# Second expert pass of a transformer layer: rows scattered into per-expert regions and results scattered back to token order, in place of two gathers

### Which function is being tuned?

```python
x = x + attn_a(layernorm(x))     # a linear mix, per batch
x = x + ffn(layernorm(x))        # mixture of experts, first pass
x = x + attn_b(layernorm(x))     # softmax attention, 16 heads of 8, 256 keys
x = x + ffn(layernorm(x))        # mixture of experts, second pass, same weights

def ffn(x):                      # 8 experts of 128 -> 512 -> 128, and one shared
    p = softmax(x @ gate_w + gate_b)
    values, indices = top_k(p, 2)
    values = values / (values.sum(-1, keepdims=True) + 1e-9)
    h = gelu(einsum('bsd,edi->bsei', x, ew1) + eb1)
    y = einsum('bsei,eid->bsed', h, ew2) + eb2
    w = (one_hot(indices, 8) * values[..., None]).sum(2)
    return x + mlp(x, sh_w1, sh_b1, sh_w2, sh_b2) + einsum('bse,bsed->bsd', w, y)
```

### What does the change do?

Only the second expert pass and the attention ahead of it change. The attention is unrolled over its 16 batches. While it runs, groups 0 to 2 are normed, transposed, and given logits, masks and ranks; the last group has the same beside the first shared blocks. Ranks within an expert are summed by matmuls into one PSUM tile for three parts (groups 0 and 1, group 2, group 3). GpSimd scatters each token's row twice, once for each of its experts, into a fixed region of that expert in DRAM; the row carries, in 16 more columns, the row number that its result is to have. The queue on SyncE loads blocks from these regions by plain DMA at addresses from registers. GpSimd scatters each routed result to token order, and SyncE loads them in token order.

```diff
+    RW = 2 * D + 2 * E
+    ER = T * P + BR
+    GC = 4
+    NC = T // GC
+    PARTS = ((0, 2 * GT), (2 * GT, GT), (3 * GT, GT))
...
+        region_dram = nc.dram_tensor("rows1", [E * ER + BR, RW], F16, kind="Internal").ap()
+        ytok_dram = nc.dram_tensor("ytok1", [TOPK * T * P, D], F32, kind="Internal").ap()
...
+        POSTS = {7: {6: ("P", 0), 11: ("P", 1)}, 8: {6: ("P", 2), 11: ("P", 3)},
+                 11: {0: ("P", 4), 6: ("P", 5), 11: ("P", 6)}, 12: {0: ("P", 7), 6: ("gate", 7)}, 13: {11: ("rank", 0)},
+                 14: {6: ("P", 8), 8: ("P", 9), 11: ("P", 10), 12: ("P", 11), 15: ("gate", 11)}, 15: {9: ("rank", 1)}}
+        VARS = {5: 0, 9: 1, 13: 2}
...
-            with eng.Fori(0, (NBATCH - 4) // GB) as i:
...
+            for b in range(NBATCH):
...
+                body(b, b % 2, Body(b, at, kinds, last_two(b - 1, before), group, split), output, ahead, project)
...
+            def load_blocks():                       # SyncE
+                sp.wait_ge(Post.table, 1)
+                ends = registers(pad_i, 0, E, E * ER - BR)
+                for x in range(E):
+                    sp.dma_start(block_rows(ends[x]), pads()).then_inc(Post.padded, 16)
...
+                sp.wait_ge(Post.sent, 16 * TOPK * T)
+
+                def fetch(n, v, row):
...
+                    sp.dma_start(erow[:, v, :, :], block_rows(row)).then_inc(Post.load[v], 16)
...
+            def load_results():
+                m = moe[1]
+                for u in range(4):
+                    sp.wait_ge(m.y_out[u], 16 * BT * len(range(u, NBLK, 4)))
+                ys = ytok_dram.rearrange("(k t p) d -> k p t d", k=TOPK, p=P)
+                for f in range(NC):
+                    if f >= 4:
+                        sp.wait_ge(m.last, GC * (f - 3))
+                    for k in range(TOPK):
+                        sp.dma_start(ytok[:, f % 4, k, :, :], ys[k, :, GC * f:GC * (f + 1), :])\
+                            .then_inc(Post.y_in[f % 4], 16)
...
+            def post_send(g):                        # GpSimd
+                pool.wait_ge(Post.lo, g + 1)
+                pool.wait_ge(Post.slot, max(g, 1))
+                for t in range(GT * g, GT * (g + 1)):
+                    for k in range(TOPK):
+                        pool.indirect_dma_start(
+                            region_dram, bass.IndirectOffsetOnAxis(ap=slot_i[:, k, t:t + 1], axis=0),
+                            hl[:, t, :], None).then_inc(Post.sent, 16)
+
+            def send_results():
+                m = moe[1]
+                most = pool.to_reg(TOPK * T * P - 1)
+                for n in range(NBLK):
+                    u = n % 4
+                    pool.wait_ge(m.y, 2 + SA + n + 1)
+                    for t in range(BT):
+                        pool.indirect_dma_start(
+                            ytok_dram, bass.IndirectOffsetOnAxis(ap=didx[:, u, t:t + 1], axis=0),
+                            yst[:, u, t, :], None, bounds_check=most, oob_is_err=False)\
+                            .then_inc(m.y_out[u], 16)
...
-            moe_rows(1)
-            for f in range(NS):
-                if f >= 4:
-                    pool.wait_ge(moe[1].last, 2 * (f - 3))
-                fetch_y(1, f)
+            post_rows(1)
+            post_lo(1)
+            sum_first()
+            post_rows(2)
+            place_first()
+            post_lo(2)
+            for g in range(NG):
+                post_send(g)
+            send_results()
...
+            def post_rank(o, p):                     # TensorE
+                n = PARTS[p][1]
...
+                last = pe.matmul(on, upper16[:, :], chosen_here, start=True, stop=False, skip_group_check=True)
+                for d in range(1, n):
+                    last = pe.matmul(on[:, :, d:n], ones16[:, :], chosen_here[:, :, 0:n - d], start=False,
+                                     stop=p == 0 and d == n - 1, skip_group_check=True)
...
-            norm_turns(2, True)
+                def last_group_beside_shared():
...
+                    up_shared(0)
+                    up_shared(1)
+                    down_shared(0)
+                    up_shared(2)
+                    for b in range(GB * g, NBATCH):
...
+                        post_turn(TB[b % 2], b).then_inc(Post.turned, 1)
...
+                    post_rank(RANK3, 2)
...
-            std(2)                                   # ScalarE
-            norm(2)
...
+                    if s == 3 and body.var is not None:
+                        post_std(body.var)
+                    if (b, s) in ((6, 7), (10, 9), (14, 0)):
+                        post_hi((6, 10, 14).index(b))
...
+                    if body.post(s, "P"):
+                        name = body.posts[s]
+                        _, o = attn_full(body, name)
+                        post_copy(o.bitcast(F16), name[1])
+                        if name[1] not in (0, 8):
+                            post_gate(o, name[1] - 1)
...
-            norm(2)                                  # VectorE
+                    if (b, s) in ((12, 8), (15, 2)):
+                        dve.wait_ge(Post.gate, 2 * GB if b == 12 else 3 * GB)
+                        Route.first(b // 15, part_of(glog, b // 15))
...
+                    last_group_beside_shared()
+                    Route.weights(0, 1)
+                    scattered()
+                    for n in range(SA, NS):
+                        result_shared(n)
+                    Route.weights(2, 2)
+                    for f in range(NC):
+                        if f == 0:
+                            dve.wait_ge(m.y, 2 + NBLK + NS)
+                        combine_loaded(f)
```

More of the change, by code:

```diff
@@ L149, in build @@
         slotb = sb("slotb", [P, E, T], F32)
-        e8 = [sb(f"e8_{i}", [P, E], F32) for i in range(4)]
+        e8 = [sb(f"e8_{i}", [P, E], F32) for i in range(5)]
         slot = sb("slot", [P, TOPK, T], F32)
@@ L260, in build @@
             xT = sem("n_xT")
+        class Post:
+            merge = sem("p_merge")
+            var = sem("p_var")
+            std = sem("p_std")
+            rstd = sem("p_rstd")
+            norm = sem("p_norm")
+            hi = sem("p_hi")
+            lo = sem("p_lo")
+            added = sem("p_added")
+            turned = sem("p_turned")
+            xT = sem("p_xT")
+            logits = sem("p_logits")
+            gate = sem("p_gate")
+            shifted = sem("p_shifted")
+            exp = sem("p_exp")
+            mask = sem("p_mask")
+            rank = sem("p_rank")
+            ranked = sem("p_ranked")
+            slot = sem("p_slot")
+            step = sem("p_step")
+            summed = sem("p_summed")
+            table = sem("p_table")
+            padded = sem("p_padded")
+            sent = sem("p_sent")
+            load = [sem(f"p_load{v}") for v in range(4)]
+            didx = sem("p_didx")
+            y_in = [sem(f"p_y_in{v}") for v in range(4)]
         class Mix:
@@ L275, in __init__ @@
             def __init__(self, r):
[L276 to L286, removed]
+                if r == 0:
+                    self.logits = sem("m0_logits")
+                    self.shifted = sem("m0_shifted")
+                    self.exp = sem("m0_exp")
+                    self.step = sem("m0_step")
+                    self.mask = sem("m0_mask")
+                    self.rank = sem("m0_rank")
+                    self.onehot = sem("m0_onehot")
+                    self.inblk = sem("m0_inblk")
+                    self.numbered = sem("m0_numbered")
+                    self.index = sem("m0_index")
+                    self.tok = sem("m0_tok")
+                    self.rows_out = sem("m0_rows_out")
+                    self.gath = [sem(f"m0_gath{u}") for u in range(4)]
+                    self.ygath = [sem(f"m0_ygath{u}") for u in range(4)]
                 self.up = sem(f"m{r}_up")
@@ new lines, in place_first @@
+            def place_first():
+                n = PARTS[0][1]
+                pool.wait_ge(Post.ranked, 1)
+                link(pool.tensor_tensor(gcnt, gcnt, over(ebase[:, :], 2, n), ALU.add))
+                for k in range(TOPK):
+                    last = pool.tensor_tensor(chosen[:, k, :, :], part_of(mask[k], 0),
+                                              gcnt.rearrange("p e t -> p t e"), ALU.mult)
+                link(last)
+                for k in range(TOPK):
+                    fold(slot_f[:, k, :], chosen[:, k, :, :], ALU.add)
+                pool.tensor_copy(slot_i[:, :, 0:n], slot_f[:, :, :]).then_inc(Post.slot, 1)
@@ L800, in moe_blocks, with inverse_beside_shared @@
                 pe.wait_ge(ewt_used, NE)
[L801 to L812, removed]
+                def inverse_beside_shared():
+                    up_shared(0)
+                    up_shared(1)
+                    for n in range(SA):
+                        down_shared(n)
+                        if n == 1:
+                            rank()
```

(88 more changed lines are left out.)

643 lines of the change are left out of this document (486 added, 157 removed).

### Where does the old version spend its time?

How to read it: one execution, slowest core, us unless ns; L and a number is a source line. 1 busy time by engine, 2 the same in 40 slices (tenths; PEclk the granted TensorE clock), 3 DMA queues, 4 the chain that set the end, 5 groups by cost and what they waited for, 6 DMA issues and landing times.

```text
span 921.5 us, 23822 instructions
## 1 busy us (share of the span) xinstructions
PE 686.9 (75%) x7840; PEld 493.2 (54%) x7841; DVE 668.0 (72%) x1374; ACT 520.6 (56%) x1212; POOL 474.9 (52%) x459
## 2 busy tenths in 40 slices
PE   1365299699999258899899899992897999995000
PEld 1243299588889223344344444431896998885000
DVE  7889968477775348899899899967794777772222
ACT  3275454366666144888888888873643766662000
POOL 3974306678780778482340300002256888835775
PEclk9999589799999755999899999996797999998555
DMA  6230210133343111010000000000201233341223
GB/s 181 81 80 0 59 34 1 47 93 84 88 80 55 52 46 35 7 36 14 0 0 0 0 0 0 2 1 23 70 2 30 81 83 90 85 67 49 74 77 86
DMA packets 55995, 43.65 MB, mean 47 GB/s; under 512 B 8228, under 2 KB 50120, under 8 KB 55944
## 3 DMA queue, kind: packets, MB, share of 16 engines
q0 software_dynamic: 9088, 18.63, 9.5%
q1 hardware_dynamic: 46856, 24.35, 9.3%
HBM read 26.44 MB, written 16.52 MB: 47 GB/s over the span
## 4 chain that ended last, share of the span: by engine, by line
PE 47%; POOL 19%; DVE 17%; issue 9%; ACT 3%; DMA 3%; DVEq 1%; SPq 0%; POOLq 0%; ACTq 0%
PE ps L659 26%; POOL scratch L594 10%; POOL gy L608 8%; PE ps L770 6%; PE ps L966 6%; DVE xn L1352 5%; PE ps L785 4%; DVE mx L1656 2%; PE ps L979 2%; DVE hl L1359 1%; PE ps L676 1%; PE ps L824 1%; DMA scratch<-rows,tok_i 1%; DVE rnorm L1380 1%; DMA xres<-in_L_attn_a_x 1%
## 5 line engine op out<-in xcount | busy, mean ns | idle before, releaser
L594 POOL DMA_INDIRECT scratch<-rows,tok_i x156 | 183.2, 1175 | 53.5 <-issue 46.6
L1136 ACT ACTIVATE h<-ps,b1T 128x256 f32<-128x256 f32 x440 | 171.7, 478 | 62.3 <-PE ps L659 62.3
L1656 DVE TENSOR_REDUCE mx<-ps 128x2 f32<-128x512 f32 x256 | 171.3, 687 | 24.9 <-PE ps L659 23.2
L1240 ACT ACTIVATE scratch<-ps 128x512 f32<-128x512 f32 x256 | 148.1, 601 | 36.2 <-PE ps L659 34.7
L608 POOL DMA_INDIRECT gy<-ysorted,slot_i x128 | 122.0, 953 | 76.1 <-DMA ysorted<-yst 38.1
L659 PE MATMUL ps<-xg,w1s 128*128 128x256 f16 x936 | 119.6, 280 | 9.6 <-issue 9.4
L770 PE MATMUL ps<-w2s,hhi 128*128 x1248 | 117.3, 219 | 0.0
L659 PEld LDWEIGHTS ps<-xg,w1s 128*128 x936 | 89.8, 100 | 24.3 <-issue 13.1
L659 PE MATMUL ps<-kst,qst 32*128 32x256 f16 x512 | 93.3, 289 | 8.8 <-DVE mx L1656 8.6
L1505 DVE SCALAR_TENSOR_TENSOR hlo<-h,hhi 128x1024 f16<-128x1024 f32 x78 | 95.6, 1225 | 2.7
L1162 ACT ACTIVATE xg<-ps 128x512 f16<-128x512 f16 x78 | 46.6, 597 | 88.7 <-PE ps L824 88.7
(11 more groups left out here) (215 smaller groups left out, 1348.6 us busy)
## 6 DMA issues: line engine op xcount, KB each, us to landing
ysorted<-yst SPq DMA_DIRECT2D x78, 128.0 KB, 1.8
h<-in_L_ffn_ew SPq DMA_DIRECT2D x16, 256.0 KB, 3.1
rows<-hl SPq DMA_DIRECT2D x8, 512.0 KB, 3.5
scratch<-rows,tok_i POOLq DMA_INDIRECT x156
xres<-in_L_attn_a_x SPq DMA_DIRECT2D x4, 512.0 KB, 5.8
gy<-ysorted,slot_i POOLq DMA_INDIRECT x128, 2.5
out_x<-xres SPq DMA_DIRECT2D x4, 512.0 KB, 3.3
b2s<-in_L_ffn_eb SPq DMA_DIRECT2D x1, 512.0 KB, 4.9
```

The costliest lines, as they stand in the source:

```text
L594: pool.indirect_dma_start(grow[:, BT * (f % 4) + t, :], None, rows_dram[r], bass.IndirectOffsetOnAxis(ap=tok_i[:, n:n + 1], axis=0))\
L1136: last = act.activation(h32[:, u % 2, f], HB[u % 2][:, f], ACT.Gelu_apprx_tanh, bias=b1T[:, ds(e * CH + c, 1)], scale=1.0 / PS)
L1240: act.activation(prb[:, (s // 4 * 4 + (s + 2) % 4) % 8, :], ps[:, s % 2, :], ACT.Exp, scale=HD ** -0.5 / (PS * PS))\
L1656: dve.tensor_reduce(mx[:, c, j:j + 5:4], ps[:, 2 + s % 2, :].rearrange("p (n k) -> p n k", n=2), AX_X, ALU.max).then_inc(Att.mx, 1)
```

### What were the times without the change?

| what | before |
|---|---|
| device time, median of 3 | 920.14 us |
| profiled execution: its own time, its span | 923.21 us, 921.5 us |
| busy PE, DVE, ACT, POOL | 686.9, 668.0, 520.6, 474.9 us |
| chain that ended last: PE, POOL, DVE, issue | 47%, 19%, 17%, 9% |
| line L594, gathers of rows (both passes) | 156, 183.2 us busy |
| line L608, gathers of results (both passes) | 128, 122.0 us busy |

### What was expected?

TensorE was taken to bound the attention and routed stretch, GpSimd's scatters the routed start, and 64 gathers the old tail. Sum: 920 - 8 - 2 - 50 = 860 us, range 838 to 886.

### What happened to the run time?

The edit saved 5.9% of the run time.

The changed kernel takes 866.87 us (median of 4 executions, 863.95 to 869.96), where the kernel before took 920.18 us beside it; the ratio is 0.9407 with a 95% interval of 0.9385 to 0.9429. The forecast was 860 us, range 838 to 886. The profiled execution took 864.54 us, with a span of 862.7 us.

What follows compares the result with a forecast made beforehand.

Steps and rivals of the forecast that it cites:

- the tail: After the last block: plain loads of 4 MB replace 64 gathers, 72 us without matmul become about 22, roughly 50 us less.
- priced like a gather: GpSimd's row scatters ahead of the routed blocks: 1.25 us each, as for a gather, so 64 take 80 us.
- the way to a slower kernel: Scatter costs GpSimd 2 us: sends end 48 us later, routed stretch 28 us more, 936 us; slower given 0.06.
- Two scatters per routed block: Routed stretch: TensorE stays the limit, 86.41 of 90 us, and two scatters per block fit in it as two gathers did.
- direct loads: Routed stretch: loading blocks directly takes 2 us off.
- GpSimd's 64 scatters: Ahead of the routed blocks: they can start only late in batch 13, near 611, and take 80 us.
- end near 692 us: Ahead of the routed blocks: row scatters starting near 611 end near 692 at best.
- the 702 forecast: Start of the routed blocks: around 702, where they began near 710, so 8 us gained.
- grow by 16 us: Attention: 12 us of TensorE time plus a few of stalls; last attention result near 645 instead of 629.

### Why was the prediction right?

The main cause of the outcome, 53 us less, is the tail. Before, GpSimd issued 64 gathers of results after the last block, at 60.6 us busy and 19.2 us of issue; now the results are scattered while blocks are computed, and plain loads bring 4 MB in 18.3 us. With the scatters of results alone undone the kernel took 924.2 us, as much as before the change, and from the last routed result to the end it was 90.4 us again, where the changed kernel has 34.3. The parts ahead of the tail cancel: the attention is 19.9 us longer, and from there to the first routed block it is 20.6 us shorter.

Point by point:

- The tail was forecast to give 50 us and gave 55.3. The stretch behind the last matmul was put at 72 us and was 79.3; what stays of it was put at 22 us of additions and a last store and is 24.0. The additions take 17.9 us of that and the last store 3.6 behind them. The loads, started 8 us ahead of the additions, had landed in time, and no addition waited.
- A scatter was priced like a gather, 1.25 us each. The scatters of rows took 62.6 us busy and 18.9 us of issue for 64, or 1.27 us: the way to a slower kernel, 2 us each, did not come about.
- Two scatters per routed block were to fit into TensorE's time, and direct loads to take 2 us off that stretch. It is 123.7 us long, against 124.1 before and 124.0 with the scatters of results undone: the first held, and of the 2 us there was 0.4.
- That GpSimd's 64 scatters, and not the routing of the last group, set the start of the routed blocks was right. The last group's row numbers were written at 666.2 us, the last scatter was issued at 698.1. Started 14 us earlier, the scatters left a hole without a matmul of 1.1 us instead of 11.7. The forecast had them end near 692 us; they ended 7 us later, because the first had to wait until 617.2 us for GpSimd's subtraction in the norm of group 2. The routed blocks nevertheless started within 3 us of the 702 forecast, by luck: 10 us had been allowed from the last scatter to the first block, and it took 5.6. The old start had been read as 710 and was 707.8, so the gain at that point was 3 us and not 8.
- The attention was to grow by 16 us and grew by 19.9. The size was near, the split was not: 12 of the 16 us were to be TensorE's own time, and a few the stalls that work on VectorE and ScalarE brings. In the trace the transposes and logits beside the attention keep TensorE busy for 4.8 and 3.9 us. Done twice over, in one execution, they made the five batches that hold the 12 pieces of transposes 4.0 us longer; the ranks were not doubled. Two batches make up 12.6 us: batch 12, with the routing steps of groups 0 and 1 on VectorE (18.6 of 20.6 us busy, before 14.8 of 16.0), is 4.6 us longer, and batch 13, with the table switch for a square root, 8 us. Of these 8, 4.1 are the granted clock: the batch took 23.94 us with 10 us of it at a granted clock of 0.50, and 19.86 at 1.0 in the kernel with TensorE's transposes and logits done twice, which changes nothing in this batch. What else makes it longer than the 15.92 us before was not taken apart.

The Trainium skill (TensorE: Matmul & The Clock Gate, What's actually happening) says that "the default state is throttled, and activity releases the throttle". This case agrees in kind: in the last 21.5 us, without a matmul, the granted clock is 0.50. In batch 13 TensorE waited 2.6 of 9.5 us and went on at 0.50, which is 1.2 GHz, for 10 us in which it was busy all the time. The fall is not certain: the same 2.6 of 9.5 us in the kernel with the transposes and logits done twice left the clock at 1.0.

What stays open: the attention was not made shorter. With the square root moved off ScalarE the kernel took 865.8 us, with VectorE's work in the long batches spread out besides 881.9, and with the row scatters and the additions of the tail started earlier on top 880.8, where the changed kernel took 866.9. Spreading shortened three long batches by 2.2 to 2.7 us each and made three others 3.9, 9.5 and 12.2 us longer. What did help, 7 to 8 us, lay behind the attention: the row scatters started earlier (859.5 us). Which order of work would keep the clock up in all batches was not found.

### What carries over to other kernels?

Look first for stretches at the end in which one slow issuer works alone; a scatter issued as each block finishes hides the same per-row cost that a gather behind the last block exposes, and that was worth more here than all other parts together. Work moved beside a stage whose engines are 86 to 96% busy is not free: price the waits that it brings, and with them the clock that TensorE can lose afterwards, and not only its own duration. When a late issuer is on the chain, count backwards from its last piece: starting the first scatter 14 us earlier closed 10.6 us of a hole of 11.7, and 7 us of that reached the time.

### What did the runs show of the hardware that was not expected?

- A few microseconds of waiting can cost several more in clock. In the changed kernel's batch 13, TensorE was busy 6.94 of 9.5 us and then ran 10 us at a granted clock of 0.50; with VectorE's work spread out, in batch 7, it was busy 2.62 of 5.4 us and then ran 17 us at 0.50. In the first case the batch lost 4.1 us by it, more than the 2.6 us of waits. In another kernel the same 6.94 of 9.5 us left the clock at 1.0.
- A logarithm and an exponential in turn loaded a table each time, 1.28 us per load, four loads in one batch.
- Small operations on VectorE stretched while GpSimd worked on large ones: beside one on 128x1024 elements a 128x16 operation that takes 0.20 us (median of 32 in the changed kernel) took 1.73 us, and beside one on 128x512 the next took 1.00 instead of 0.23. Each ended within 0.1 us of the end of the GpSimd operation (486.43 and 486.38 us, 487.47 and 487.38). The Trainium skill (GPSIMD Engine Reference, 8. Key points) says that GpSimd "Shares its SBUF interfaces with VectorE", with contention where an instruction of VectorE runs in a 2-port mode or has two inputs in SBUF. The trace is in line with it for the second operation, which has two such inputs; in which mode the first ran, no run here shows, and none took the overlap away alone.
